# A resnorm kernel over a polynomial of an adjacency matrix: order of the first transfers and products, the masked step, and the 74-row transfers

**Profile.** The page is one execution under the profiler, slowest core; times in us unless marked ns, Lnnn a source line. Parts: engine busy times, 40 slices in busy tenths (PEclk is TensorE's granted clock), DMA queues, the critical chain, the costliest instruction groups (busy, mean ns, idle before and its releaser), DMA issues. The chain is left out here.

```text
span 243.6 us, 3079 instructions
## 1 busy us (share of the span) xinstructions
PE 228.5 (94%) x1104; PEld 189.0 (78%) x1104; DVE 161.9 (66%) x289; ACT 79.2 (33%) x165; POOL 150.2 (62%) x156
## 2 busy tenths in 40 slices
PE   7799999589999999998999999999999999999961
PEld 2588888478888888886888888888888888866741
DVE  2699985206994308798097089779879925719884
ACT  5566845020900094202049109009008004020010
POOL 0029999980892049893017788788878878540560
PEclk9999999979999999999999999999999999999995
DMA  6999999326997134880460410410400010010130
GB/s 194 405 333 361 351 280 393 136 98 212 296 344 247 65 120 142 314 322 21 135 254 0 145 27 1 145 27 0 145 22 5 13 24 5 0 22 3 22 68 12
DMA packets 13578, 34.78 MB, mean 143 GB/s; under 512 B 3929, under 2 KB 7174, under 8 KB 13568
## 3 DMA queue, kind: packets, MB, share of 16 engines
q1 hardware_dynamic: 11760, 32.24, 37.7%
q0 software_dynamic: 1808, 2.42, 4.5%
HBM read 33.70 MB, written 0.96 MB: 142 GB/s over the span
## 5 line engine op out<-in xcount | busy, mean ns | idle before, releaser
L436 PE MATMUL ps<-b_hi,at_hi 128*128 128x512 f32 (+3 forms) x324 | 85.0, 368 | 1.2 <-ACT q L339 1.2
L436 PE MATMUL ps<-b_lo,at_hi 128*128 128x512 f32 (+4 forms) x270 | 73.5, 368 | 0.0
L436 PE MATMUL ps<-b_hi,at_lo 128*128 128x512 f32 (+4 forms) x270 | 73.4, 368 | 0.0
L436 PEld LDWEIGHTS ps<-b_hi,at_hi 128*128 128x128 f32 (+1 forms) x324 | 56.0, 184 | 12.2 <-ACT q L339 1.5
L587 DVE SCALAR_TENSOR_TENSOR keep<-a_ring,row_vec 128x1354 bf16<-128x1354 f32 (+1 forms) x22 | 38.9, 1766 | 29.4 <-DMA row_vec<-vec_dram 19.1
L807 POOL DMA_INDIRECT keep<-y_dram,top_at x40 | 43.0, 1074 | 22.1 <-DVE top_at L634 11.0
L436 PEld LDWEIGHTS ps<-b_lo,at_hi 128*128 128x128 f32 (+1 forms) x270 | 46.7, 184 | 8.8
L436 PEld LDWEIGHTS ps<-b_hi,at_lo 128*128 128x128 f32 (+1 forms) x270 | 46.8, 184 | 8.8
L318 ACT ACTIVATE at_raw<-at_raw,b_scale 128x128 f32<-128x128 f32 x87 | 26.3, 389 | 35.5 <-DMA at_raw<-in_adj_t 35.5
L698 DVE SCALAR_TENSOR_TENSOR h<-keep,coef,h 128x64 f32<-128x64 f32 (+1 forms) x44 | 16.0, 364 | 27.0 <-DMA keep<-y_dram,top_at 24.9
L780 POOL TENSOR_SCALAR at_raw<-at_raw,b_scale 128x128 f32<-128x128 f32 x9 | 7.9, 877 | 29.3 <-DMA at_raw<-in_adj_t 29.1
(11 more groups left out here) (116 smaller groups left out, 209.7 us busy)
## 6 DMA issues: line engine op xcount, KB each, us to landing
a_ring<-in_adj SPq DMA_DIRECT2D x26, 677.0 KB, 6.2
at_raw<-in_adj_t SPq DMA_DIRECT2D x8, 768.0 KB, 5.9
row_vec<-vec_dram SPq DMA_DIRECT2D x3, 677.0 KB, 4.0
at_raw<-in_pairs SPq DMA_DIRECT2D x11, 128.0 KB, 6.6
a_ring<-in_adj_tail SPq DMA_DIRECT2D x2, 677.0 KB, 9.1
at_raw<-in_adj_t SPq DMA_DIRECT2D x12, 64.0 KB, 6.3
a_ring<-in_adj SPq DMA_DIRECT2D x2, 338.5 KB, 3.2
keep<-y_dram,top_at POOLq DMA_INDIRECT x40, 2.4
```

The costliest lines, as they stand in the source:

```text
L436: mm = nc.tensor.matmul(ps[0:w, base + c:base + c + cw], left[:, b, k, 0:w], right[:, k, c:c + cw], start=(k == 0 and n == 0), stop=(k == ...
```

**Old kernel.**

- time, median of 3 runs: 245.66 us (245.08 to 248.49)
- the profiled execution's own time: 245.64 us
- its span: 243.6 us
- busy share of TensorE, VectorE, GpSimd, ScalarE: 94%, 66%, 62%, 33%
- mean granted TensorE clock, whole span: 0.98
- the same from 45.3 to 52 us: 0.83
- data moved: 34.78 MB, mean 143 GB/s

**Computes.**

```python
def lap(A):                       # row and column scaling by 1/sqrt(row sum)
    dinv = 1 / sqrt(A.sum(-1)); return A * dinv[:, None] * dinv[None, :]
t = sigmoid(theta)                # two gate values
S = lap(adj)
P = I + t[0] * S + t[1] * S @ S   # the large product, 1354 x 1354 x 1354
S = lap(P)
S = S where S is among the 4 largest of its row, else 0
out = layernorm(x + (S @ x) @ W.T + b)
```

**Modification.** The transfer of x and W goes first, and ScalarE's queue issues the second half of block 0. TensorE multiplies 5 blocks of zeros instead of 14, then x and W. Block 0 is split into its high part in three pieces (677, 347 and 330 columns); VectorE sums the third itself, and makes the first factor from the row sum and the gate in one operation. The gate's diagonal matrix moves from GpSimd to ScalarE, half of the first low part from VectorE to GpSimd, and the masked step of Y from GpSimd to VectorE. The last tile's chunks are cut so that its diagonal lies in the first; the mix of the last tile adds `final_ps` before its last gathered row. A load of 74 rows and the last store are each cut into 64 and 10 rows.

```diff
-    LAST_CHUNKS = [(CUT, BANK), (CUT + BANK, N - CUT - BANK), (0, CUT)]
+    LAST_CHUNKS = [(N - BANK, BANK), (CUT, N - CUT - BANK), (0, CUT)]
+    THIRD = 2 * BANK
+    EVEN = 64
-    WARM = 14
+    WARM = 5
...
         @block.sync
+                if n == K + T - 1:
+                    sp.dma_start(a_ring[0:EVEN, s, :], src[0:EVEN, :]).then_inc(a_in[s], 16)
+                    sp.dma_start(a_ring[EVEN:LAST, s, :], src[EVEN:LAST, :]).then_inc(a_in[s], 16)
+                else:
+                    sp.dma_start(a_ring[0:src.shape[0], s, :], src).then_inc(a_in[s], 16)
...
+            sp.dma_start(q[:, 0, 0:XW + C], xw_t).then_inc(xw_in, 16)
             sp.dma_start(a_ring[:, 0, 0:HALF], adj[0:128, 0:HALF]).then_inc(half_in[0], 16)
-            sp.dma_start(a_ring[:, 0, HALF:N], adj[0:128, HALF:N]).then_inc(half_in[1], 16)
             sp.dma_start(keep[:, PICKED - 256:PICKED - 256 + FIRST], first).then_inc(first_in, 16)
...
-                if k == 2:
-                    sp.dma_start(q[:, 0, 0:XW + C], xw_t).then_inc(xw_in, 16)
...
-            sp.dma_start(out[(T - 1) * 128:N, :], h[0:LAST, T - 1, :]).then_inc(stored, 16)
-            sp.wait_ge(stored, 32)
+            sp.dma_start(out[(T - 1) * 128:(T - 1) * 128 + EVEN, :], h[0:EVEN, T - 1, :]).then_inc(stored, 16)
+            sp.wait_ge(stored, 48)
         @block.scalar
+            act.dma_start(a_ring[:, 0, HALF:N], adj[0:128, HALF:N]).then_inc(half_in[1], 16)
             act.wait_ge(cleared, 1)
             nc.scalar.activation(unread_gate[:, :], to_rows[:, 0:2], ACT.Sigmoid)
-            for i in range(2):
-                half = slice(i * HALF, i * HALF + HALF)
+            for i, part in enumerate((slice(0, HALF), slice(HALF, THIRD))):
                 act.wait_ge(half_in[i], 16)
-                nc.scalar.activation(b_hi[:, 0, half], a_ring[:, 0, half], ACT.Copy,
-                                     accum_out=half_sum[:, i:i + 1]).then_inc(half_ready, 1)
+                nc.scalar.activation(b_hi[:, 0, part], a_ring[:, 0, part], ACT.Copy,
+                                     accum_out=part_sum[:, i:i + 1]).then_inc(part_ready, 1)
             act.wait_ge(first_in, 16)
             nc.scalar.activation(t_gate[:, :], th_sb, ACT.Sigmoid).then_inc(gate_ready, 1)
-            pair_high(0)
+            nc.scalar.activation(b_hi[:, 0, THIRD:N], a_ring[:, 0, THIRD:N], ACT.Copy).then_inc(part_ready, 1)
+            act.wait_ge(gate_ready, 1)
+            nc.scalar.activation(t0_diag[:, :], ident, ACT.Copy, scale=t_gate[:, 0:1]).then_inc(t0_ready, 1)
...
+            act.wait_ge(normed, T)
+            act.dma_start(out[(T - 1) * 128 + EVEN:N, :], h[EVEN:LAST, T - 1, :]).then_inc(stored, 16)
         @block.tensor
-            pe.wait_ge(pair_hi, 1)
-            pe.wait_ge(half_ready, 2)
-            product(1, 0, at_hi, b_hi, start=True)
+            y_products()
+            pe.wait_ge(first_hi, 1)
+            pe.wait_ge(part_ready, 2)
+            product(1, 0, at_hi, b_hi, CHUNKS[0:2], start=True)
+            pe.wait_ge(part_ready, 3)
+            product(1, 0, at_hi, b_hi, CHUNKS[2:3], start=True)
...
-                if k == 2:
-                    y_products()
         @block.vector
+            dve.wait_ge(half_in[1], 16)
+            nc.vector.tensor_reduce(part_sum[:, 2:3], a_ring[:, 0, THIRD:N], AX.X, ALU.add).then_inc(part_summed, 1)
...
+            inverse_of(0)
+            dve.wait_ge(gate_ready, 1)
+            nc.vector.tensor_scalar(at_hi[:, 1, 0, :], first_pair[:, 1, :], rinv_k[:, 0:1], t_gate[:, 1:2],
+                                    ALU.mult, ALU.mult).then_inc(first_hi, 1)
...
+            y_raw, y_half = pair_raw[:, Y, :, :], at_hi[:, :, Y, :]
+            dve.wait_ge(pair_hi, Y)
+            nc.vector.tensor_scalar(y_raw, y_raw, b_scale[:, Y:K], tail_mask[:, 1:2], ALU.mult, ALU.mult
+                                    ).then_inc(y_masked, 1)
+            nc.vector.tensor_scalar(y_half, y_half.bitcast(f32), tail_mask[:, 0:1], None, ALU.mult).then_inc(y_masked, 1)
+            dve.wait_ge(y_masked, 2)
+            nc.vector.tensor_tensor(y_half, y_half.bitcast(f32), y_raw, ALU.add).then_inc(y_ready, 1)
...
-                if n == 1:
+                if n == 0:
                     add_diagonal(m, T + n)
...
+                    if m == T - 1 and j == TOP - 1:
+                        dve.wait_ge(final_done, 1)
+                        nc.vector.scalar_tensor_tensor(h[0:p, m, :], final_ps, e[0:p, m:m + 1], h[0:p, m, :],
+                                                       ALU.mult, ALU.add).then_inc(mixed, 1)
         @block.gpsimd
-            pool.wait_ge(gate_ready, 1)
-            pool.tensor_scalar(t0_diag[:, :], ident, t_gate[:, 0:1], None, ALU.mult).then_inc(t0_ready, 1)
+            pool.wait_ge(part_ready, 1)
+            pool.tensor_tensor(b_lo[:, 0, 0:HALF], a_ring[:, 0, 0:HALF], b_hi[:, 0, 0:HALF].bitcast(f32), ALU.subtract
+                               ).then_inc(first_lo, 1)
...
-                if k == KW - 1:
-                    pool.wait_ge(pair_hi, K)
-                    raw = pair_raw[:, Y, :, :]
-                    pool.tensor_scalar(raw, raw, b_scale[:, Y:K], None, ALU.mult).then_inc(y_scaled, 1)
-                    pool.wait_ge(y_scaled, 1)
-                    masked_y(raw, at_hi[:, :, Y, :], (y_ready, 1), 1)
```

More of the change, by code:

```diff
@@ L77, in program @@
         rowsum = sb("rowsum", [128, K])
-        half_sum = sb("half_sum", [128, 2])
+        part_sum = sb("part_sum", [128, 3])
         rinv_k = sb("rinv_k", [128, K])
@@ L146, in program @@
         gate_ready, cleared, t0_ready, h_init = sem("gate_ready"), sem("cleared"), sem("t0_ready"), sem("h_init")
-        half_ready, first_sum, hi_full = sem("half_ready"), sem("first_sum"), sem("hi_full")
+        part_ready, part_summed, first_sum, hi_full = (
+            sem("part_ready"), sem("part_summed"), sem("first_sum"), sem("hi_full"))
+        first_hi, first_lo = sem("first_hi"), sem("first_lo")
         rinv_ready, scale_ready = sem("rinv_ready"), sem("scale_ready")
         lo_full, tail_ready = sem("lo_full"), sem("tail_ready")
-        diag_sum, diag_hi, y_scaled, y_ready = sem("diag_sum"), sem("diag_hi"), sem("y_scaled"), sem("y_ready")
+        diag_sum, diag_hi, y_masked, y_ready = sem("diag_sum"), sem("diag_hi"), sem("y_masked"), sem("y_ready")
         pair_hi, pair_lo, third_scaled, third_hi = (
@@ L181, in diagonal_blocks, with arrivals @@
             return [m] if m < T - 1 else [X, Y]
+        def arrivals(n):
+            s = ring_slot(n)
+            split = n >= K + T - 1 and s == ring_slot(K + T - 1)
+            return 16 * sum(ring_slot(j) == s for j in range(1, n + 1)) + (16 if split else 0)
         def loads_of(k):
@@ L196, in load_a @@
                     sp.wait_ge(lo_full, n - RING + 1)
+                    if n == RING:
+                        sp.wait_ge(first_lo, 1)
                 if n >= K:
@@ L204, in load_a @@
                 s = ring_slot(n)
-                sp.dma_start(a_ring[0:src.shape[0], s, :], src).then_inc(a_in[s], 16)
+                if n == K + T - 1:
[3 more added lines that the diff above has]
+                    sp.dma_start(a_ring[0:src.shape[0], s, :], src).then_inc(a_in[s], 16)
             def load_pair(k):
@@ L214, in load_third @@
                 elif k:
-                    sp.wait_ge(pair_hi, k + 1)
+                    sp.wait_ge(pair_hi, k)
                     if k < KW:
@@ L280, in pair_high @@
             def pair_high(k):
-                raw, halves = (first_pair, slice(1, 2)) if k == 0 else (pair_raw[:, k, :, :], slice(0, 1 if k == 1 else 2))
-                if k:
-                    act.wait_ge(pair_in[k], 16)
+                halves = slice(0, 1 if k == 1 else 2)
+                act.wait_ge(pair_in[k], 16)
                 act.wait_ge(scale_ready, k + 1)
-                nc.scalar.activation(at_hi[:, halves, k, :], raw[:, halves, :], ACT.Copy,
+                nc.scalar.activation(at_hi[:, halves, k, :], pair_raw[:, k, halves, :], ACT.Copy,
                                      scale=b_scale[:, k:k + 1]).then_inc(pair_hi, 1)
+            act.dma_start(a_ring[:, 0, HALF:N], adj[0:128, HALF:N]).then_inc(half_in[1], 16)
             act.wait_ge(cleared, 1)
             nc.scalar.activation(unread_gate[:, :], to_rows[:, 0:2], ACT.Sigmoid)
-            for i in range(2):
-                half = slice(i * HALF, i * HALF + HALF)
+            for i, part in enumerate((slice(0, HALF), slice(HALF, THIRD))):
                 act.wait_ge(half_in[i], 16)
-                nc.scalar.activation(b_hi[:, 0, half], a_ring[:, 0, half], ACT.Copy,
-                                     accum_out=half_sum[:, i:i + 1]).then_inc(half_ready, 1)
+                nc.scalar.activation(b_hi[:, 0, part], a_ring[:, 0, part], ACT.Copy,
+                                     accum_out=part_sum[:, i:i + 1]).then_inc(part_ready, 1)
             act.wait_ge(first_in, 16)
```

(39 more changed lines are left out.)

**Outcome.** New time over old: 0.9758, so faster.

| | before | after |
|---|---|---|
| time, median (lowest to highest) | 245.37 us (244.6 to 248.49) | 239.17 us (238.76 to 239.61) |
| ratio, 95% interval | | 0.9758 (0.9719 to 0.9797) |
| span of the profiled execution | 243.6 us | 236.9 us |
| busy share of TensorE, VectorE, GpSimd, ScalarE | 94%, 66%, 62%, 33% | 95%, 69%, 62%, 33% |

The account below looks back on a forecast made before the run. The prediction took TensorE, busy 94% of the span, to bound the kernel. Its terms summed as 245.7 - 5.4 - 1.4 - 0.6 + 1.3 = 239.6 us, range 237.8 to 241.8.

Parts of the forecast that it names:

- the main term: Masked step of Y: TensorE's 3.8 us wait for GpSimd and 1.6 us of low clock behind it removed, 5.4 us.
- the load: The 74-row load: VectorE's 6.96 us wait for it lies in a stretch with slack, so nothing was counted.
- the start: Start of the kernel: late gate values and a low clock at block 0 cost together 1.3 us, an estimate.
- the tail: End of the kernel: the diagonal's addition and the addition of final_ps leave the path, 0.6 us gained.
- nearly no rest behind step Y: After the masked step: TensorE has nearly no rest until 234.6 us, so everything behind should move with it.
- late gate values: At the start: 389 KB more ahead of the gate values' transfer delays them by up to 1 us.
- a shorter chain: At the start: the shorter chain behind the gate values gives back 0.4 us.
- a low clock: At block 0's start: nine warm-up products fewer can leave the clock low, costing about 1 us.
- the products of x and W off the later path: Between two steps these products hold TensorE 1.4 us; at the start they fill a wait, gaining 1.4 us.
- the diagonal's addition: In the tail: this addition leaves the path to the last gathers, 0.3 us gained.
- the addition of `final_ps`: In the tail: this addition goes ahead of the last row that lands, 0.3 us gained.

**Why the prediction was right, and which of its steps were not.**

The time, 239.17 us against a forecast of 239.6 us, and its direction were right, and so was the main term. Three other steps were not, and that the sum came out so close is luck: in the traces the load gave 1.32 us that was not forecast, while the start cost 0.76 us more and the tail gave 0.38 us less than forecast.

- **The main cause: the masked step of Y moved from GpSimd to VectorE, with TensorE's wait behind it.** The prediction took a 3.8 us wait and 1.6 us of low clock off the path. Right: from the last full step to tile 2 the trace gained 5.58 us, and with the masked step put back on GpSimd, all else as changed, the kernel took 243.9 us, so 4.7 of the 6.2 us hang on it. VectorE was free at 40.8 us and needed 1.4 us, with some 4 us to spare before TensorE asked.
- **Missed: the 74-row load counted for nothing, since VectorE's 6.96 us wait for it lay in a stretch "with slack", and TensorE was taken to have nearly no rest behind step Y.** VectorE had slack, but what hung on its chain had not. The second degree vector feeds a root on ScalarE; ScalarE empties tile 3 only behind that root, and TensorE needs tile 3's PSUM for tile 5. The trace of before has that wait, 1.16 us at 115.75 us. With the load whole again the changed kernel took 241.02 us, 1.85 us more, and TensorE waited 1.11 us there. With the masked step alone in the kernel before, three of four executions took 241.96 to 242.93 us; in the one of them with a timeline TensorE came earlier to the same barrier and waited 3.68 us. With the split load added to it, all four took 237.2 to 238.16 us. So the split load secured the gain of the masked step; that it is always needed is not shown, since one execution without it took 238.18 us.
- **Missed in size: the start, 1.3 us, cost 2.06 us.** The prediction named late gate values (up to 1 us, less 0.4 us for a shorter chain) and a low clock (about 1 us), which add up to as much as 1.6 us. The gate values were on time (7.24 us against 7.15 us); block 0's first half was 2.2 us late behind x and W, and the row sum of the block then set the start, 0.56 us late. The other 1.5 us are the clock: five products of zeros and a rest left TensorE at its lower level when block 0 began. With fourteen zeros instead of five block 0 took 3.90 us instead of 5.41 us, and the kernel 237.03 us. The cost also varies: in three other timelines that start with five zeros block 0 took 6.03 to 6.37 us.
- **Right in size: the products of x and W off the later path**, 1.4 us forecast and 1.49 us in the trace. But they gave less than the start lost, 2.06 us: the masked step and the split load alone in the kernel before took 237.74 us, the whole change 239.17 us, and the whole change with fourteen zeros 237.03 us.
- **Missed in part: the tail (from VectorE's reading of the last chunk to the last store's issue), 0.6 us, gave 0.22 us.** The prediction took the diagonal's addition off the path to the last gathers and put the addition of `final_ps` ahead of the last row that lands. The diagonal did leave that path. The addition of `final_ps` did not get ahead: its line stands ahead of the last row's, but inside the loop behind the wait for that row. With the wait set behind the addition the tail took 6.46 us in one execution, against 6.56 to 6.73 us in four with the tail as changed.

The clock is a part of why single executions differ. TensorE rested 3.82 us in the kernel before, and nine products then took 3.47 us instead of 1.88 us, at a mean granted clock of 0.51 (0.83 over 45.3 to 52 us, the rest included): close to the lower of its levels, 1.2 and 2.4 GHz. The Trainium skill, "TensorE: Matmul & The Clock Gate", Part 1 (What's actually happening), has the same two levels and the engine's recent activity as what chooses between them. The traces agree: products of 512 columns of zeros came 0.43 us apart at the start, and six products of a block took 2.43 us from the first to the next group, or 1.24 us. With the masked step back on GpSimd the ten executions' mean clocks fall from 0.991 to 0.972 as their times rise from 242.16 to 245.46 us. The clock on record does not explain every difference: in the changed kernel the two faster executions have 0.987 and 0.988, the two slower ones 0.990.

The 74-row load's 391 KB moved at 62 GB/s, with 0.16 of the DMA engines' time busy (80 to 83 us in the kernel before, where little else ran). The windows view gives the stretch, its length, the busy time of TensorE, its weight loads, VectorE, ScalarE and GpSimd, then the granted clock, the DMA share and the rate:

```profile
80.00:83.00 3.00, 3.00 (x16) 2.57 (x15) 0.00 (x0) 0.00 (x0) 0.00 (x0) 1.00 0.16 62
```

The Trainium skill, "DMA: Bandwidth & Descriptors", section "Why a DMA increments its semaphore by 16 and not by 1", has the number of engines as the largest divisor of the row count up to 16: 2 for 74 rows, 16 for 64 and 10 for 10. The trace agrees in size: 0.16 of 16 engines is 2.6. Whole, the load took 12.4 us from its issue to its reader's start; as 64 and 10 rows it had landed at most 4.6 us after the second issue.

**What to carry to other kernels.**

An engine with idle time may still stand at the head of a chain that another engine's buffer hangs on: follow the wait that the busiest engine does have (here 1.16 us) back to its source before a transfer is counted as off the path, since taking time out ahead of it can make that wait grow (to 3.68 us). Warm-up products are worth keeping until the first real product comes: nine of them fewer cost 2.1 us here (239.17 against 237.03 us). An operation moved up in the text has moved in time only if it also stands ahead of the wait that it was to pass.

**What the runs showed of the hardware.**

- The granted clock in the profile reads 1.00 from 0 to 12 us in both kernels, though the zeros were 0.43 us apart and block 0's first six products took 2.62 us in the changed kernel, against 1.60 us with fourteen zeros. The spacing, not that record, showed the lower level at the start; in mid-kernel the record did move (0.51 behind the 3.82 us rest).
- Four executions of the changed kernel with fourteen zeros lay within 0.14 us, and with five zeros within 0.85 us. Kernels in which TensorE rested inside (1.11 us with the load whole, 2.37 us with the masked step on GpSimd, 3.68 us with the masked step alone, each as profiled) spread over 3.3 to 4.75 us; two of these three also start with five zeros, which adds up to 1 us to the spread.
- VectorE's first factor (128x128) took 0.80 us at 7.83 us while GpSimd worked on the first low part (6.94 to 8.55 us); a VectorE operation on a block of that size at 8.73 us, with GpSimd idle, took 0.35 us. The slow one ended 0.08 us behind GpSimd's. Whether GpSimd was the reason was not tried.
